# First mixture of experts: up products on scaled 16-bit parts instead of 32-bit parts, and two products instead of three for one down chunk

**Profiler page.** How to read it: one execution, slowest core, us unless ns; L and a number is a source line. 1 busy time by engine, 2 the same in 40 slices (tenths; PEclk the granted TensorE clock), 3 DMA queues, 4 the chain that set the end, 5 groups by cost and what they waited for, 6 DMA issues and landing times. The chain is left out here.

```text
span 1457.5 us, 30470 instructions
## 1 busy us (share of the span) xinstructions
PE 1367.0 (94%) x10990; PEld 1014.6 (70%) x10990; DVE 1002.6 (69%) x1666; ACT 787.2 (54%) x1150; POOL 83.6 (6%) x74
## 2 busy tenths in 40 slices
PE   6899999999969899999989999978999678999999
PEld 4566655555536489999977787755666355899998
DVE  7566677666657468666647877876999743676665
ACT  3677777777754446554432232227888302554553
POOL 0000000000012300000011111110000000000000
PEclk9899999999989989999999999987999798899999
DMA  4333444333324077656116333218777120676662
GB/s 155 84 87 86 115 118 86 87 90 87 68 91 148 1 255 275 219 197 209 47 41 191 105 126 115 87 58 174 174 174 174 44 56 4 225 260 210 224 209 98
DMA packets 135903, 191.44 MB, mean 131 GB/s; under 512 B 77066, under 2 KB 98668, under 8 KB 132637
## 3 DMA queue, kind: packets, MB, share of 16 engines
q1 hardware_dynamic: 135837, 190.53, 44.4%
HBM read 154.34 MB, written 17.48 MB: 118 GB/s over the span
## 5 line engine op out<-in xcount | busy, mean ns | idle before, releaser
L174 PE MATMUL psum<-m_x_hi,m_gu_hi 128*128 128x256 f32 x780 | 222.7, 286 | 0.3 <-DVE m_gu_lo L2121 0.3
L175 PE MATMUL psum<-m_x_hi,m_gu_lo 128*128 128x256 f32 x780 | 222.3, 285 | 0.0
L176 PE MATMUL psum<-m_x_lo,m_gu_hi 128*128 128x256 f32 x780 | 222.2, 285 | 0.0
L1582 DVE TENSOR_REDUCE x_peaks<-psum 128x2048 f32 (+1 forms) x64 | 146.4, 2291 | 50.1 <-PE psum L1460 50.1
L174 PEld LDWEIGHTS psum<-m_x_hi,m_gu_hi 128*128 128x128 f32 x780 | 150.7, 193 | 3.4 <-issue 1.9
L175 PEld LDWEIGHTS psum<-m_x_hi,m_gu_lo 128*128 128x128 f32 x780 | 150.7, 193 | 1.5
L176 PEld LDWEIGHTS psum<-m_x_lo,m_gu_hi 128*128 128x128 f32 x780 | 150.6, 193 | 0.0
L1724 DVE TENSOR_TENSOR e_wqp<-e_wqp,x_probs 128x1024 f32<-128x1024 f32 x124 | 141.8, 1220 | 3.4 <-ACT x_probs L1739 3.0
L1739 ACT ACTIVATE x_probs<-psum 128x1024 f32<-128x1024 f32 x128 | 124.1, 1022 | 28.1 <-PE psum L1781 27.2
L486 ACT ACTIVATE x_probs<-psum 128x1024 f32<-128x1024 f32 x128 | 124.4, 1031 | 9.1 <-PE psum L373 8.2
L486 ACT ACTIVATE x_w_raw<-psum 128x1024 f32<-128x1024 f32 x128 | 124.4, 1033 | 6.2 <-DVE x_w_lo L521 4.5
(11 more groups left out here) (340 smaller groups left out, 2768.8 us busy)
## 6 DMA issues: line engine op xcount, KB each, us to landing
m_gu_raw<-in_m_gu SPq DMA_DIRECT2D x41, 768.0 KB, 4.2
e_w<-x_keys_dram SPq DMA_DIRECT2D x45, 512.0 KB, 6.9
m_gu_raw<-in_m_gu SPq DMA_DIRECT2D x18, 1024.0 KB, 4.9
x_ctx_raw<-in_ctxT SPq DMA_DIRECT2D x64, 256.0 KB, 2.8
m_dn_raw<-in_m_down SPq DMA_DIRECT2D x16, 768.0 KB, 4.3
m_dn_raw<-in_m_down SPq DMA_DIRECT2D x18, 512.0 KB, 5.1
x_keys_dram<-x_keys_hi SPq DMA_DIRECT2D x16, 512.0 KB, 3.2
x_keys_dram<-e_wqp SPq DMA_DIRECT2D x16, 512.0 KB, 2.6
```

Of the source, the lines that this page charges most:

```text
L174: pe.matmul(out, a[0], b[0], start=start, stop=False, skip_group_check=True)
L175: pe.matmul(out, a[1], b[0], start=False, stop=False, skip_group_check=True)
L176: return pe.matmul(out, a[0], b[1], start=False, stop=stop, skip_group_check=True)
L1582: dve.tensor_reduce(peaks[:, t, 4 * m:4 * m + 4, bass.ds(k, 1)].rearrange("p h k -> p (h k)"), g.psum[:, at:at + BANKS, :], AX, ALU.max).t ...
```

**Old kernel.**

| | us |
|---|---|
| median of 3 runs (lowest, highest) | 1458.68 (1456.78, 1463.8) |
| the profiled execution's own time | 1459.23 |
| its span in the profile | 1457.5 |
| TensorE busy with matmuls, whole span | 1367.0 (94%) |
| VectorE busy, whole span | 1002.6 (69%) |
| ScalarE busy, whole span | 787.2 (54%) |
| first up product of the first mixture starts at | 520.08 |

**Computes.**

```python
H, I, E, K = 512, 352, 16, 2
logits = einsum('th,eh->te', x, gate_w)
topk_w, topk_idx = top_k(softmax(logits), K)
...
g = silu(einsum('ech,ehi->eci', buf, w_gate))
u = einsum('ech,ehi->eci', buf, w_up)
expert_out = einsum('eci,eih->ech', g * u, w_down)
...
sh = einsum('ti,ih->th', silu(x @ ws_gate) * (x @ ws_up), ws_down)
return y + sh
```

**Patch.** The activations are scaled by 2^10 and split into two 16-bit floating parts. For each part of the weights ScalarE first squares all of them with a running sum, GpSimd casts the sum, TensorE adds the sums of all partitions with one matmul against ones, VectorE makes a power of two of it (and its inverse), and ScalarE and VectorE then split the scaled weights into 16-bit parts. The inverse goes into the activation and the gating product. For the second chunk of the third part, which has 64 rows of hidden values, the low hidden values are put into the upper 64 rows and the down weights are loaded there a second time, so that two products do the work of three. The matmul of the sums stands in TensorE's order after the down products, for the part three ahead.

```diff
+    TILES, SCALINGS, M0_X_SCALE = PARTS * PAIRS, 3, 10
-        x_hi = sb("x_hi", [P, NC, L], F32R)
+        x_hi = sb("x_hi", [P, NC, L], F16)
...
-        gu_hi = [sb(f"gu_hi{p}", [P, NC, WIDTH[p]], F32R) for p in range(PARTS)]
+        gu_hi = [sb(f"gu_hi{p}", [P, NC, WIDTH[p]], F16) for p in range(PARTS)]
...
+        sum_at = [g.bank[2 * p][:, 0:1] for p in range(PARTS)]
...
             def _(pool):
...
+                for n in range(TILES):
+                    pool.wait_ge(gu_squared, n + 1)
+                    pool.tensor_copy(sums16[:, n % PARTS:n % PARTS + 1],
+                                     sums[:, n % PARTS:n % PARTS + 1]).then_inc(gu_cast, 1)
...
             def _(act):
-                def round_up(k, p):
+                def square(k, n, p):
                     act.wait_ge(gu_loaded[p], 16 * k + 16)
+                    ...
+                    act.activation(squares[:, :, 0:WIDTH[p]], gu_raw[p][:, :, :], ACT.Square,
+                                   accum_out=sums[:, p:p + 1]).then_inc(gu_squared, 1)
+
+                def round_up(n, p):
+                    act.wait_ge(gu_scaled, SCALINGS * n + SCALINGS)
                     for cs in HALVES:
-                        act.activation(gu_hi[p][:, cs, :], gu_raw[p][:, cs, :], ACT.Copy).then_inc(gu_rounded, 1)
+                        act.activation(gu_hi[p][:, cs, :], gu_raw[p][:, cs, :], ACT.Copy,
+                                       scale=scale_up[:, p:p + 1]).then_inc(gu_rounded, 1)
...
-                round_up(0, 0)
+                square(0, 0, 0)
                 act.wait_ge(shift_ready, 1)
                 for t in range(NT):
                     act.activation(scores[:, t, 0:E], logits[t], ACT.Exp,
                                    bias=stat[:, t, 0:1], accum_out=stat[:, t, 1:2]).then_inc(exps_ready, 1)
-                round_up(0, 1)
-                round_up(0, 2)
+                round_up(0, 0)
+                square(0, 1, 1)
+                square(0, 2, 2)
+                round_up(1, 1)
                 activate(0, 0, 0)
+                round_up(2, 2)
...
                     for p in range(first, PARTS):
-                        activate(k, p, at)
+                        n = PARTS * k + p
+                        def square_ahead():
+                            if PARTS * at + p + 4 < TILES:
+                                square(k + 1 + (p + 1) // PARTS, n + 4, (p + 1) % PARTS)
+
+                        activate(k, p, at, square_ahead)
                         round_hidden(k, p, at)
                         if at + 1 < PAIRS:
-                            round_up(k + 1, p)
+                            round_up(n + 3, p)
...
             def _(dve):
+                def scale(n, p):
+                    dve.wait_ge(gu_summed, n + 1)
+                    dve.tensor_scalar(power[:, :], sum_at[p].bitcast(I32), -0.5 / 2 ** 23, 205.0,
+                                      ALU.mult, ALU.add).then_inc(gu_scaled, 1)
+                    dve.wait_ge(gu_scaled, SCALINGS * n + 1)
+                    dve.tensor_scalar(scale_up[:, p:p + 1].bitcast(I32), power[:, :], 2.0 ** 23, None,
+                                      ALU.mult).then_inc(gu_scaled, 1)
+                    dve.tensor_scalar(scale_back[:, p:p + 1].bitcast(I32), power[:, :], -2.0 ** 23,
+                                      (254 - M0_X_SCALE) * 2.0 ** 23, ALU.mult, ALU.add).then_inc(gu_scaled, 1)
+
                 def split_up(n, p):
                     for i, cs in enumerate(HALVES):
                         dve.wait_ge(gu_rounded, 2 * n + i + 1)
-                        dve.tensor_tensor(gu_lo[p][:, cs, :], gu_raw[p][:, cs, :], gu_hi[p][:, cs, :].bitcast(F32),
-                                          ALU.subtract).then_inc(gu_split, 1)
+                        dve.scalar_tensor_tensor(out=gu_lo[p][:, cs, :], in0=gu_raw[p][:, cs, :],
+                                                 scalar=scale_up[:, p:p + 1], in1=gu_hi[p][:, cs, :],
+                                                 op0=ALU.mult, op1=ALU.subtract).then_inc(gu_split, 1)
...
                         hide(n, p)
                         weigh(k, n, p)
+                        if at + 1 < PAIRS:
+                            scale(n + 3, p)
                         split_hidden(n, p)
                         if at + 1 < PAIRS:
                             split_up(n + 3, p)
...
             def _(pe):
+                def total(n, p):
+                    pe.wait_ge(gu_cast, n + 1)
+                    if not isinstance(n, int) or n >= PARTS:
+                        pe.wait_ge(h_ready, 2 * n - 4)
+                    pe.matmul(sum_at[p], ones16[:, :], sums16[:, p:p + 1], start=True, stop=True).then_inc(gu_summed, 1)
...
                     for t in range(NT):
                         for f in range(2):
+                            if (p, f) == (2, 1):
+                                for b in (dn_hi, dn_lo):
+                                    last = pe.matmul(y_bank[t], h_hi[:, 2, 1, t * P:(t + 1) * P], b[:, 2, 1, :],
+                                                     start=False, stop=False, skip_group_check=True)
+                                continue
                             last = product3(pe, y_bank[t], [b[:, p, f, t * P:(t + 1) * P] for b in (h_hi, h_lo)],
                                             [b[:, p, f, :] for b in (dn_hi, dn_lo)], False, False)
...
+                pe.wait_ge(ones_ready, 1)
+                total(0, 0)
                 pe.wait_ge(x_split, 1)
-                up(0, 0, 0)
+                up(0, 0, 0, lambda: total(1, 1))
+                total(2, 2)
                 up(1, 1, 0, turn_route)
                 pe.wait_ge(route_taken, 1)
+                total(3, 0)
                 up(2, 2, 0)
                 up(3, 0, 1)
                 down(0, 0)
+                total(4, 1)
                 down(1, 1)
...
+                def body(m, ahead):
                     for p in range(PARTS):
-                        n = PARTS * (i + 2) + p
+                        n = PARTS * m + p
                         up(n, p, 1)
                         down(n - 2, (p + 1) % PARTS)
+                        if ahead:
+                            total(n + 3, p)
```

More of the change, by code:

```diff
@@ L1902, in stage_moe0 @@
     WIDTH, GU_AT = (4 * P, 4 * P, 3 * P), (0, NC * 4 * P, NC * 8 * P)
-    DN_LOADS, WEIGHT_LOADS = (16, 16, 32), (16, 16, 48)
+    DN_LOADS, WEIGHT_LOADS = (16, 16, 48), (16, 16, 48)
+    TILES, SCALINGS, M0_X_SCALE = PARTS * PAIRS, 3, 10
     with ExitStack() as ctx:
@@ L1911, in stage_moe0 @@
         route_dram = nc.dram_tensor("m0_route_dram", (TOTAL, L), F32, kind="Internal").ap()
-        x_hi = sb("x_hi", [P, NC, L], F32R)
-        x_lo = sb("x_lo", [P, NC, L], F32R)
+        x_hi = sb("x_hi", [P, NC, L], F16)
+        x_lo = sb("x_lo", [P, NC, L], F16)
         gu_raw = [sb(f"gu_raw{p}", [P, NC, WIDTH[p]], F32) for p in range(PARTS)]
-        gu_hi = [sb(f"gu_hi{p}", [P, NC, WIDTH[p]], F32R) for p in range(PARTS)]
-        gu_lo = [sb(f"gu_lo{p}", [P, NC, WIDTH[p]], F32R) for p in range(PARTS)]
+        gu_hi = [sb(f"gu_hi{p}", [P, NC, WIDTH[p]], F16) for p in range(PARTS)]
+        gu_lo = [sb(f"gu_lo{p}", [P, NC, WIDTH[p]], F16) for p in range(PARTS)]
+        squares = sb("squares", [P, NC, WIDTH[0]], BF16)
+        sums = sb("sums", [P, PARTS], F32)
+        sums16 = sb("sums16", [P, PARTS], BF16)
+        ones16 = sb("ones16", [P, P], BF16)
+        power = sb("power", [P, 1], I32)
+        scale_up = sb("scale_up", [P, PARTS], F32)
+        scale_back = sb("scale_back", [P, PARTS], F32)
         dn_raw = sb("dn_raw", [P, PARTS, 2, D], F32)
@@ L1938, in stage_moe0 @@
         first_summed = sem("first_summed")
+        ones_ready, gu_squared, gu_cast, gu_summed, gu_scaled = (
+            sem(n) for n in ("ones_ready", "gu_squared", "gu_cast", "gu_summed", "gu_scaled"))
+        sum_at = [g.bank[2 * p][:, 0:1] for p in range(PARTS)]
         gu_loaded, dn_loaded, weight_loaded = ([sem(f"{n}{p}") for p in range(PARTS)]
@@ L1954, in chunk_of, with gate_rows @@
             return slice(0, P), b[:, 0:L], b[:, L:2 * L]
+        def gate_rows(p, f):
+            return slice(REST, P) if (p, f) == (2, 1) else slice(0, P)
         def down_ahead(k, p):
@@ L1968, in load_down @@
             if p == 2:
-                sp.dma_start(dn_raw[0:REST, p, 1, :], A[tag + "down_rest"][k]).then_inc(dn_loaded[p], 16)
+                for rows in (slice(0, REST), slice(REST, P)):
+                    sp.dma_start(dn_raw[rows, p, 1, :], A[tag + "down_rest"][k]).then_inc(dn_loaded[p], 16)
         def load_weight(sp, k, p):
@@ L1992, in _ @@
             def _(pool):
-                pool.memset(dn_raw[REST:P, 2, 1, :], 0.0).then_inc(rest_cleared, 1)
+                pool.memset(ones16[:, :], 1.0).then_inc(ones_ready, 1)
+                pool.wait_ge(ones_ready, 1)
+                pool.memset(dn_lo[REST:P, 2, 1, :].bitcast(F32), 0.0).then_inc(rest_cleared, 1)
```

(112 more changed lines are left out.)

**Forecast.** TensorE, never stopping in the 160 us of the loop, was taken to bound the stage. The terms -12.5 - 4 + 3 + 9 + 1 = -3.5 us gave 1455 us, range 1446 to 1465.

**After the run.** Slower: a run takes 1.2% more time than it did.

The kernel with the change takes 1476.38 us (median of 4 runs, 1472.95 to 1477.02), before 1457.76 us: the ratio is 1.0117 (95% interval 1.0094 to 1.0139), so it became slower by some 17 to 19 us. The profiled execution took 1476.58 us, its span is 1474.8 us. Runs of one kernel differ with the clock that was granted. In the two profiles 3.4 us of the difference lie ahead of the stage's first product, most of it in code that is the same, and the stage itself is longer by 14.05 us.

A forecast was written before the change was run, and what follows sets the result against it.

The forecast's parts named there:

- 16-bit up products give 12.5 us: In the stage, 1188 up products at 0.109 us instead of 0.12 us from start to start save about 12.5 us.
- Two products instead of three for the short chunk give 4 us: In the rest chunk, 18 down products of 0.23 us each are dropped, saving TensorE about 4 us.
- The sums' matmuls cost 3 us, and the loop at most 1 us of waits at the third part: 27 matmuls at 0.1 us cost 3 us; loop waits at the short third part cost perhaps 1 us in all.
- The start loses 9 us: First up product 4 to 5 us later, part 1's split about 1, second down products some 3; together about 9 us.
- The strongest way to slower: From sum to next sum takes 0.7 us longer than a part over 24 parts, plus 17 us: about 1472 us; slower 0.18.
- ScalarE at 85%, still under TensorE: In the loop ScalarE gets 2 us more per part of some 7.5 us: about 85% busy, less than TensorE.

**Why the prediction was wrong.**

The forecast was 1455 us, in 1446 to 1465, a gain of 3.5 us; the measured time is 1476.38 us against 1457.76. The main cause: finding the scale on the chip puts, for each part of the weights, a matmul of the sums of squares into TensorE's order, and TensorE stands there until values that lie behind a later squaring have been read. With the scale as a constant the kernel took 1451.55 us, with a ratio of 0.996 to before, against 1.0117 with the scale found; in the profiles the stage was 12.7 us shorter than before with the constant and 14.05 us longer with the scale found. With only two orders mended (that matmul released one chunk earlier, and one load issued earlier) the kernel took 1460.49 us.

- *16-bit up products give 12.5 us.* Right in kind, somewhat more in size: 0.1075 us each from start to start in place of 0.12, which is 14 to 15 us for 1188 products. The Trainium skill says, under "TensorE: Matmul & The Clock Gate", section "Weight-path perf modes — Fast Weight Load (FWL) and DoubleRow", that a load of 128 weights of a type other than FP32 goes in a faster way. By that, the weight loads should be shorter, and the trace agrees: 194 ns before, 100 ns after. No run shows whether this, or something else, makes the distance between products shorter.
- *Two products instead of three for the short chunk give 4 us.* Right: with the constant scale the down products of the third part take 2.37 us instead of the 2.84 of a full part, 4.2 us for 9 pairs. Not foreseen, and small: the first 32-bit product after the 16-bit ones costs 0.08 us more, some 2 us for 27 parts.
- *The sums' matmuls cost 3 us, and the loop at most 1 us of waits at the third part.* This step failed. The matmul itself takes about 0.04 us in the loop, but it was priced at 0.1 us with its weight load and its wait, and not by what holds it. It waited until both chunks of hidden values of the part three before had been read from PSUM (the memory of TensorE's results), and the second chunk's activation stands in ScalarE's order behind a 2 us squaring. In the loop this costs about 1.1 us in each of five pairs (23.32 us against 22.23 with the constant scale), not 1 us in all. Ahead of the loop three waits of 6.58, 2.53 and 2.97 us make 12.1 us; in the longest of them the squaring itself waited 4.57 us for a late load. The lower clock behind them (granted 0.71 and 0.66 in 5 us behind the first two) costs some 4.6 us more (48 up products in 6.54 and 6.69 us instead of 5.16; 12 down products in 4.57 us, without the wait that follows, instead of 2.84). None of what lies ahead of the loop stood in the sum.
- *The start loses 9 us.* It lost 6.8: the first up product came 4.0 us later (4 to 5 forecast), the split of part 1 was late by 1.6 us (1), the second down products by 1.2 us (3). But the reason given, squaring and sum, is not the only one that suffices: with a constant scale, without either, the first up product came just as late (8.61 us after the first gate product, 8.72 with the change, 4.70 before). Rounding and splitting had been put behind the gate's maximum and exponentials; with the old order there, and the constant scale, the distance was 4.90 us. No run shows what that order would give with the scale found.
- *The strongest way to slower: the ring from one sum through scaling, rounding, activation and squaring to the next outlasts each part by 0.7 us, 1472 us.* The ring was the right place to look, and the loop was the wrong part of it. With that matmul released one chunk earlier and the load issued earlier TensorE had no such wait left in the loop, at some 7.5 us per part. Ahead of the loop it had then 3.9 and 2.8 us of work between sums that come 7.5 and 7.2 us apart. That 1472 us lies near the measured 1476.38 is luck: the time went by another path.
- *ScalarE at 85%, still under TensorE.* It stood at 77%, and its time was not the loss: with a constant scale and all squares kept the kernel took 1457.35 us, and a pair of the loop took as long as without squares. It is what stands behind the squaring that counts.

Why a matmul of one column has to wait at all: its sum lies in the bank of an earlier part. The Trainium skill says, under "PSUM — Partial Sum Buffer", section "PSUM bank collisions raise a hardware error", that two engines in the same bank and quadrant (32 partitions) at the same time give an error and mostly wrong data. No run here shows such an error. But the change asked for more than that: the bank holds the first chunk alone, and releasing the matmul after this chunk's read, one number in the wait, brought 1468.64 us instead of 1476.38.

What stays open: the waits of 3.4 and 2.5 us ahead of the loop that are left with both orders mended. By the trace the ring is longer there than TensorE's work, but a different order, with more products between the sums, was not tried. Of the 3.4 us by which the two profiles differ ahead of the stage, some 1.4 us arise around 460 to 480 us, where the granted clock is 0.91 instead of 1.00; the profile with the constant scale, with the same code there, shows 1.00, so this part belongs to the run and not to the change. Another 0.9 us lie directly ahead of the first gate product (4.31 us from the transposes of the activations to it, instead of 3.38). The profiles of the six other changed kernels have 4.07 to 4.37 us there, so this part seems to come with the change; its cause is not known.

**What to carry to other kernels.**

A small instruction in the order of the engine that bounds is priced by what it waits for and by what stands behind it, not by its own length: its waits have to be traced back through each engine's order, above all in the iterations ahead of the steady loop, where buffers, loads and work between two such instructions are different. When work is moved one part earlier (here a squaring four parts ahead instead of a rounding three ahead), the loads that it needs have to move with it. Test a data-dependent scale against a constant first: it shows what the cheaper products are worth before the finding of the scale is paid.

**What the runs showed of the hardware.**

With a scale per row, read from memory, ScalarE's operations took longer: the activation of 128x256 from PSUM to 32-bit went from 382 to 463 ns, and rounding of 128x1024, whose output also became 16-bit, from 1043 to 1140 ns. VectorE's product of the hidden values went from 418 to 480 ns with the scale as a third operand, which is also another instruction. No run takes the scale operand away alone.

An idle stretch cost twice: after 6.58 us without work TensorE's granted clock was 0.71 in the next 5 us, and the first 14 up products started up to 0.22 us apart, twice the 0.1075 us of the full clock.
